# Moving the queries, the weight pieces and h of each attention block from the synchronising queue to ScalarE's queue

**Trace summary.** The page is one execution under the profiler, slowest core; times in us unless marked ns, Lnnn a source line. Parts: engine busy times, 40 slices in busy tenths (PEclk is TensorE's granted clock), DMA queues, the critical chain, the costliest instruction groups (busy, mean ns, idle before and its releaser), DMA issues. The chain is left out here.

```text
span 4321.8 us, 129961 instructions
## 1 busy us (share of the span) xinstructions
PE 3721.5 (86%) x45413; PEld 1870.9 (43%) x45413; DVE 2867.2 (66%) x6885; ACT 2765.4 (64%) x4675; POOL 1880.9 (44%) x1519
## 2 busy tenths in 40 slices
PE   7880289989998998999899989998998999859997
PEld 4550144434443444444444444443444444436664
DVE  5667367766766676677666766775767677636664
ACT  1220177767776776777677767776777677636663
POOL 1115244444444444444444444444444444425555
PEclk9995599999998999999999999999999999979998
DMA  3431488888887888788888878888888788657884
GB/s 100 123 110 36 90 179 193 194 193 189 195 191 185 190 190 198 181 193 195 186 191 189 190 182 194 193 194 188 194 189 194 187 192 194 159 148 192 195 191 101
DMA packets 430147, 753.43 MB, mean 174 GB/s; under 512 B 216071, under 2 KB 336824, under 8 KB 362568
## 3 DMA queue, kind: packets, MB, share of 16 engines
q1 hardware_dynamic: 395400, 713.07, 70.1%
q0 software_dynamic: 28608, 33.86, 4.3%
q10 hardware_dynamic: 6016, 5.08, 0.4%
HBM read 123.85 MB, written 94.18 MB: 50 GB/s over the span
## 5 line engine op out<-in xcount | busy, mean ns | idle before, releaser
L909 POOL TENSOR_TENSOR p_f_l<-p_by_query,p_f_h 128x1024 f16<-128x1024 f32 x512 | 1094.2, 2137 | 1211.7 <-DVE p_f_h L1137 1210.4
L1141 DVE TENSOR_REDUCE p_mx<-p_ps_a 128x1 f32<-128x512 f32 x1024 | 701.9, 685 | 237.1 <-PE p_ps_a L1395 233.2
L1374 PE MATMUL p_ps_s<-p_keys,p_q_s 96*32 96x512 f16 x8192 | 645.0, 392 | 166.9 <-ACT p_by_head L993 70.2
L993 ACT COPY p_by_head<-p_ps_s 128x1024 f32<-128x1024 f32 x512 | 518.4, 1013 | 374.5 <-DMA p_by_query<-p_by_head 199.4
L1037 ACT ACTIVATE p_p<-p_ps_a,p_st 128x512 f32<-128x512 f32 x1024 | 699.0, 689 | 45.5 <-DVE p_st L1146 30.0
L1189 DVE COPY p_pt<-p_ps_t 128x1024 f32<-128x1024 f32 x512 | 621.5, 1214 | 71.0 <-PE p_ps_t L1408 71.0
L997 ACT ACTIVATE p_by_head<-p_ps_s 128x1024 f32<-128x1024 f32 x512 | 524.9, 1025 | 182.6 <-PE p_ps_s L1374 177.5
L1408 PE MATMUL p_ps_t<-p_ident,p_p 128*128 128x128 f32 x4096 | 569.6, 283 | 25.1 <-DVE p_q_s L1234 21.3
L1395 PE MATMUL p_ps_a<-p_dd,p_mixer 64*64 64x512 f32 x4096 | 563.9, 621 | 0.0
L1408 PEld LDWEIGHTS p_ps_t<-p_ident,p_p 128*128 128x128 f32 x4096 | 447.1, 143 | 257.7 <-issue 175.6
L1004 ACT ACTIVATE p_dd<-p_by_query 128x1024 f32<-128x1024 f32 x512 | 541.0, 1057 | 1.3 <-DMA p_by_query<-p_by_head 1.3
(11 more groups left out here) (214 smaller groups left out, 5296.5 us busy)
## 6 DMA issues: line engine op xcount, KB each, us to landing
p_by_query<-p_by_head SPq DMA_DIRECT2D x4096, 128.0 KB, 2.4
p_wt<-weights_d SPq DMA_DIRECT2D x78, 512.0 KB, 4.1
p_rows<-sorted_d SPq DMA_DIRECT2D x39, 520.0 KB, 6.2
p_q_s<-parts_d SPq DMA_DIRECT2D x384, 32.0 KB, 1.8
p_keys<-parts_d SPq DMA_DIRECT2D x24, 512.0 KB, 7.5
h_d<-p_hc SPq DMA_DIRECT2D x64, 128.0 KB, 1.7
v_d<-p_vs SPq DMA_DIRECT2D x64, 128.0 KB, 1.9
parts_d<-p_qt_hi SPq DMA_DIRECT2D x64, 128.0 KB, 2.4
```

The costliest lines, as they stand in the source:

```text
L909: nc.gpsimd.tensor_tensor(f_l[:, k], by_query[:, t, 0], f_h[:, k], ALU.subtract).then_inc(fl_done.sem, 1)
L993: nc.scalar.copy(by_head[:, pb, hq, 0], ps_s[:]).then_inc(d_out.sem, 1)
L1141: nc.vector.tensor_reduce(mx[:, g % 2, x:x + 1], ps_a[:, g % 2, x], AX_X, ALU.max).then_inc(mx_done.sem, 1)
L1374: last_mm = pe.matmul(ps_s[i * HD:(i + 1) * HD, mh], q_s[:, g // 4, kind, g % 2 * 4 + i, g // 2 % 2 * HD:(g // 2 % 2 + 1) * HD], keys[:, g ...
```

**Old kernel.**

| what | value |
|---|---|
| time, median of 3 runs | 4321.52 us (4310.76 to 4327.2) |
| the profiled execution's own time | 4323.71 us |
| its span | 4321.8 us |
| busy over the span: PE, DVE, ACT, POOL | 86%, 66%, 64%, 44% |
| window 1900 to 2400 us: PE busy, ACT busy | 459.54 us, 371.49 us |
| the same window: granted clock, DMA share | 0.98, 0.83 |
| regrouping transfer: count, size, median from issue to landing | 4096, 128.0 KB, 2.4 us |

**Task.**

```python
B, N, C, H = (8, 1024, 256, 8)     # as run: 8 images of 1024 tokens
qkv = (x @ w_qkv.T + b_qkv).reshape(b, n, 3, h, hd).transpose(2, 0, 3, 1, 4)
q, k, v = (qkv[0], qkv[1], qkv[2])
qgr, _ = jnp.linalg.qr(q)
kgr, _ = jnp.linalg.qr(k)
attn_grass = jnp.einsum('bhnd,bhmd->bhnm', qgr, kgr) ** 2 * grassman_scale
dots = jnp.einsum('bhnd,bhmd->bhnm', q, k)
a = jnp.concatenate([dots * scale, dots ** 2 * riem_scale, attn_grass], axis=1)
a = batch_norm(a)                                   # per channel
a = jnp.einsum('oc,bcnm->bonm', conv_w, a) + conv_b[None, :, None, None]
a = jax.nn.softmax(a, axis=-1)
out = jnp.einsum('bhnm,bhmd->bhnd', a, v)
out = out.transpose(0, 2, 1, 3).reshape(b, n, c) @ w_proj.T + b_proj
```

**Patch.** ScalarE's program begins the queries (after the squares of g 0 and g 3), the piece (g 2, behind a wait for its last reader) and h (g 4, behind a wait for its last reader). The synchronising queue keeps the regrouping, keys, v and the stores. The first queries and the first h also move. The piece is addressed through a view with one leading index.

```diff
         @block.sync
...
             def work(b, nb, blk, enter_next=None, first=False, enter=False, last=False):
...
                 for g in range(NG):
-                    if g == 0 and not last:
-                        sp.wait_ge(g_mm.sem, g_mm.done(blk * NG + 3))
-                        sp.sem_inc(pass_s, 1)
-                        queries(*follow, 0)
-                    if g == 2 and not last:
+                    if g == 2 and enter_next is not None:
                         sp.wait_ge(g_mm.sem, g_mm.done(blk * NG + 7))
                         sp.sem_inc(pass_s, 1)
-                        if isinstance(follow[1], int) and follow[1] == 0:
-                            keys_of(follow[0])
-                        queries(*follow, 1)
+                        keys_of(enter_next)
                     if not (last and g >= 4):
                         gather(*((blk, g + 4) if g < 4 else (blk1, g - 4)), True)
-                    if g == 1:
-                        piece_of(b, nb)
...
                         sp.dma_start(rows_of(blk0), hx[:]).then_inc(out_set.sem, 16)
-                        h_of(blk)
...
         @block.scalar
         def _(act):
+            def queries(b, nb, hf):
+
+                for j, part in enumerate((0, 1, 0)):
+                    act.dma_start(q_s[j * HD:(j + 1) * HD, hf, 0], dr["queries"][ds(b, 1), part, :, :, ds(nb * P + hf * 64, 64)]).then_inc(q_in[hf].sem, 16)
+
+            def piece_of(n):
+
+                act.dma_start(piece[:], dr["w12"][ds(n, 1)].rearrange("r p n -> (r p) n")).then_inc(piece_in.sem, 16)
+
+            def h_of(blk):
+                act.dma_start(hb[:], dr["h"][ds(blk, 1)].rearrange("t p c -> p t c")).then_inc(h_in.sem, 16)
...
             def body(blk, first, last):
+                if isinstance(blk, int):
+                    nb, b = (blk + 1) % NT, (blk + 1) // NT
+                else:
+                    nb, b = act.snap((blk + 1) % NT), act.snap((blk + 1) // NT)
                 for g in range(NG):
                     s = blk * NG + g
                     if not (last and g >= NG - 4):
                         angles(s + 4, g // 2 % 2, g % 2)
+                    if g in (0, 3) and not last:
+
+                        queries(b, nb, g // 3)
+                    if g == 2:
+
+                        if not first:
+                            act.wait_ge(piece_lo.sem, piece_lo.done(blk - 1))
+                            act.sem_inc(pass_a, 1)
+                        piece_of(blk)
+                    if g == 4 and not first:
+
+                        act.wait_ge(h_done.sem, h_done.done(blk - 1))
+                        act.sem_inc(pass_a, 1)
+                        h_of(blk)
```

More of the change, by code:

```diff
@@ L775, in attention @@
         pass_s = m.ctx.enter_context(nc.semaphore("p3_pass_s"))
+        pass_a = m.ctx.enter_context(nc.semaphore("p3_pass_a"))
         pass_v = m.ctx.enter_context(nc.semaphore("p3_pass_v"))
@@ L788, in _ @@
         def _(sp):
[L789 to L793, removed]
             def keys_of(b):
@@ L797, in keys_of @@
                     sp.dma_start(keys[j * HD:(j + 1) * HD], dr["keys"][ds(b, 1), part]).then_inc(k_in.sem, 16)
[L799 to L804, removed]
             def gather(blk, g, free):
@@ L818, in gather, with work @@
                     sp.dma_start(by_query[hq * 4 + i::H, t], by_head[i * HD + slot:(i + 1) * HD:2, pb, hq]).then_inc(turned_in[t].sem, 16)
-            def work(b, nb, blk, follow, first=False, enter=False, last=False):
+            def work(b, nb, blk, enter_next=None, first=False, enter=False, last=False):
                 if isinstance(blk, int):
@@ L859, in image @@
             def image(b, first=False, last=False):
-                work(b, 0, b * NT, (b, 1), first=first, enter=not first)
+                work(b, 0, b * NT, first=first, enter=not first)
                 with sp.Fori(1, NT - 1) as nb:
-                    work(b, nb, b * NT + nb, (b, sp.snap(nb + 1)))
-                follow = None if last else ((sp.snap(b + 1) if not isinstance(b, int) else b + 1), 0)
-                work(b, NT - 1, b * NT + NT - 1, follow, last=last)
+                    work(b, nb, b * NT + nb)
+                enter_next = None if last else sp.snap(b + 1) if not isinstance(b, int) else b + 1
+                work(b, NT - 1, b * NT + NT - 1, enter_next, last=last)
             for stores in (piece_out, out_set):
                 stores.start(sp)
-            queries(0, 0, 0)
             keys_of(0)
-            queries(0, 0, 1)
             sp.dma_start(v[:], dr["v"][ds(0, 1)]).then_inc(v_in.sem, 16)
-            h_of(0)
             for g in range(4):
@@ L1074, in body @@
                     weights(s, g, g > 1 or not first, blk - 1 if g == 0 and not first else None)
+            for hf in range(2):
+                queries(0, 0, hf)
             for tile, name in ((bn, "bn"), (mix_w, "mix_w"), (mask, "mask"), (conv_b, "conv_b"), (ident, "ident"), (w_proj, "w_proj"),
@@ L1081, in _ @@
                 act.dma_start(late[name][:], a[name]).then_inc(late_in.sem, 16)
+            h_of(0)
             for hf in range(2):
@@ L1893, in program @@
             "weight_pieces": weights_d.rearrange("e p k r n -> e r p k n"),
+            "w12": a["w12"].rearrange("e r p n -> (e r) p n"),
             "v": v_d, "top": top_d,
```

**Outcome.** The edit saved 1.5% of the run time.

The kernel took 4254.41 us after the change (median of 4 runs, 4244.01 to 4261.75) beside 4322.6 us before it (median of 4 runs on the same chip). The ratio is 0.9845, with a 95% interval of 0.9815 to 0.9874: faster by 68 us, or 1.6%.

What follows compares the result with a forecast made beforehand. The synchronising queue was taken to bound the attention at 48.7 us a block; 3.1 us freed, 1.8 us lost again on ScalarE, 1.2 us a block or 77 us gained, gave 4245 us, range 4170 to 4345 us.

Steps and rivals of the forecast that it cites:

- What bounds the kernel: In the 64 attention blocks the synchronising queue sets the pace, beginning transfers one after another, 48.7 us a block.
- How much the queue would need: With eight transfers a block taken off, near 5 us, the synchronising queue would need about 43.5 us a block.
- The ceiling: The most to gain is ScalarE's wait for regrouped data: 3.1 us a block times 64, about 200 us.
- The cost on ScalarE: ScalarE's queue gets 3.4 us of issuing a block plus address arithmetic; an estimated 1.8 us of the 3.1 us is lost again.
- the two bounds: Second triple ahead of ScalarE's cast in g 3: about 0.4 us uncovered if issuing runs under the activation, otherwise 1.35 us.
- The sum: Over the attention blocks, 3.1 us freed with 1.8 us lost again: 1.2 us a block gained, 77 us in all.
- The way to the other side: ScalarE's issuing hides under nothing, costing 3.4 us plus about 1 us: 1.2 us a block lost, 4400 us; slower 0.18.
- TensorE's wait for new keys: At image ends, the wait for new keys, 9.4 us each, stays.

**Why the prediction held, and where its terms missed.**

**What bounds the kernel.** The prediction said that the synchronising queue sets the pace of the attention, as it begins transfers without a pause, 48.7 us a block. That held. With the eight moved transfers begun a second time on that queue, into spare tiles, and everything else as after the change, the queue was full again (49.0 us a block) and the kernel took 4342.57 us, slower than before by 0.6% (0.4% to 0.85%). The freed time of the synchronising queue is the main cause of the 68 us. The Trainium skill, "DMA: Bandwidth & Descriptors", section "Issuing engines are not separate DMA queues", says that beginning transfers from several engines saves only the sequencer's time, which it calls usually small beside the transfer itself. The first half agrees with this trace. In the second the measurement decides: a regrouping transfer keeps the queue for 0.64 us beside 2.4 us to its landing, and 64 of them fill 41 of a block's 48.7 us.

**How much the queue would need.** It was put at 43.5 us a block. The trace after shows 48.3 us with 4.2 us of waiting in it, so 44.1 us: this term was near.

**The ceiling.** The prediction took ScalarE's wait for regrouped data, 31.1 us in ten blocks, as 3.1 us in every block, and as time that TensorE could get back. This step was wrong in both. In an inner block ScalarE waited 2.5 us, and TensorE stood ahead of its scores for 0.85 us (0.41 us for ScalarE's copy, 0.44 us with no releaser in the profile), both gone after the change; 7.14 us of the 31.1 us were one wait, in the block behind the change of image. What came back in an inner block was about 1.1 us of TensorE's time, not 3.1 us.

**The cost on ScalarE.** ScalarE's issuing was estimated to cost 1.8 us a block, for the second triple of query transfers, the piece, h and the address arithmetic. It was 0.71 us. The second triple runs beside the squares from 0.19 us behind their start and holds up the cast of the new queries by 0.71 us, and TensorE's transposes by the same; beside the kernel with the triple begun behind the cast, TensorE's schedule is 0.7 us late from there and level up to that point. With the triple begun behind the cast, the inner block fell from 48.34 to 47.62 us, and every wait of TensorE in it ended on VectorE (1.5 us in all): the piece, h and the first triple delay nothing that TensorE waits for. The prediction named this place and the two bounds, 0.4 and 1.35 us; what it added for the rest was too much.

**The sum.** A gain of 1.2 us in each of 64 blocks, 77 us, was forecast, as 3.1 us less 1.8 us (which is 1.3 us, or 83 us). An inner block gave 0.4 us (48.74 to 48.34): 1.1 us won and 0.7 us lost. Over 64 blocks that would be 26 us. Of the 59.2 us by which the attention shortened (from ScalarE's first copy of a block's softmax denominators to its last), the seven blocks that follow a block with a change of image gave 32.5 us (4.64 us each), the seven that come next after them 7.1 us, and the first interval 4.4 us. None of these was forecast. All the others together gave 15 us. So the mechanism was right, but that the total came within 10 us of the forecast is luck: a rate per block three times too high made up for gains at the changes of image that the forecast left out.

**Those seven blocks.** Behind the third group of an image's first block the 1 MB load of v goes ahead of sixteen regroupings, which then land in 4.4 us instead of 2.4 us. A queue with no slack can't make that up: ScalarE waited 7.14 us, TensorE stood for 5.89 us, and then ran for 6.3 us at the lower of its two clock levels (1.99 us for products that take 1.09 us). With a queue that has slack, the landings behind the load took 4.2 us, but the same places show 3.31 us, 2.04 us and a clock of 1.00. With v loaded only once in the kernel before, the block fell from 54.60 to 50.37 us; with the keys loaded only once it stayed at 54.60 us. So v's load and the missing slack make that block long, and not a delay behind the keys.

**The way to the other side.** A time of 4400 us would have needed issuing on ScalarE that hides under nothing, 3.4 us a block. The trace shows the transfers being begun while an activation runs, so it didn't come about. TensorE's wait for new keys at the changes of image stayed, as forecast (65.6 us in seven waits before, 70.1 us after).

**What to carry to other kernels.**

Add up what a queue's begun transfers take in a cycle: where it comes near the cycle's length, moving a few short ones to another engine's queue pays twice, in each cycle and where a large load must be made up for. Place each one behind the work that others wait for, and not only where its data is free; here that was worth 0.72 us in an inner block, though the blocks behind a change of image took more than half of it back. When reading a window that holds a rare event, look at the inner cycles and the event apart before a mean is multiplied by the number of cycles.

**What the runs showed of the hardware that was not expected.**

- TensorE's granted clock multiplied the stall. In the seven blocks behind a change of image, TensorE's longest stalls, 2.7 to 6.1 us before the change, were followed by a fall in all seven (0.91 to 0.94 over the block), and those after it, 1.7 to 2.3 us, in none. The length alone doesn't decide it: with the eight transfers begun a second time on the synchronising queue, stalls of 2.2 and 2.3 us were followed by a fall too. In the block looked at, the stall itself cost 3.85 us more than after, and the lower pace behind it 2.9 us more. The Trainium skill, "TensorE: Matmul & The Clock Gate", section "Part 1: The HAM clock gate (the "warmup" mystery)", describes a clock that idling lowers to half and activity releases; this trace agrees, with 1.99 us beside 1.09 us for the same products.
- Removing a small delay can cost elsewhere. With the second triple of queries begun behind the cast, inner blocks gained 0.72 us, but the clock fell in six of seven blocks behind a change, and they grew by 2.5 us on average, 18 us together of the some 30 us won elsewhere. The total, 4248.74 us, is no different from 4254.41 us within the intervals.
- On ScalarE three transfers of 32 KB took 1.33 us to begin beside a running activation of 1.02 us, and one of 128 KB 0.36 us. The synchronising queue took 0.59 us for a regrouping transfer of the same 128 KB, but 0.37 us for the same h before the change: the transfer makes the difference here, not the queue that begins it.
